# Second attention of a fused transformer block: another order of work within a step, and maximum, bias and exponentials for two heads at a time

## The chip, the cores and the metric

The kernel runs on one NeuronCore of a Trainium2 chip. The core has a matrix engine (TensorE, PE in the profile), a vector engine (VectorE, DVE), a scalar engine for functions (ScalarE, ACT), a general engine (GpSimd, POOL) and a sync engine (SyncE, SP) that here only issues DMAs. The metric is the time of one execution on the device in microseconds (us); lower is better.

## The reference, cut to what matters

The reference applies four layers to x of 16 batches x 128 rows x 256: a cross attention, a feed-forward with ternary weights, a second cross attention, and a second feed-forward. The change touches only the second cross attention:

```python
x = x + _L1_xattn_ref(_layernorm(x, axis=-1), ctx_2048, Wq, Wk, Wv, Wo, q_norm_w, k_norm_w, pos, itok)

# 16 query heads of 128, 4 key/value heads; keys: 128 context rows and the 128 rows themselves
q = rms_norm(draft @ Wq.T, q_norm_w)          # 16 heads
k = rms_norm(kv_in @ Wk.T, k_norm_w)          # 4 heads, 256 keys
v = kv_in @ Wv.T
q, k = rope(q, draft_pos), rope(k, full_pos)
scores = einsum('bhqd,bhkd->bhqk', q, repeat(k, 4)) * HD ** -0.5
attn = softmax(scores) @ repeat(v, 4)
return attn.reshape(...) @ Wo.T
```

## The kernel before, in words

The program is a sequence of parts: preparation, first attention, feed-forward, **second attention (`part_c`)**, feed-forward. A barrier stands between them. Only `part_c` changes.

`part_c` works on 64 **units**: a unit u is one of 16 batches and one of 4 key/value heads with its 4 query heads. It is a software pipeline written out by hand. Every engine runs `for s in range(STEPS)`, and in step s it works on several units at once: unit s-4 is projected (PROJ), s-6 is scored (SCORE), the probabilities of s-7 are made (PROBS), s-9 is multiplied with the values (ATTEND), s-10 with the output weights (OUT). Within a step each engine does its pieces in the order in which they stand in the code, and waits on counting semaphores (`wait_ge`) for pieces of other engines. There is no scheduler: the order in the text is the order on the engine. The names of the pieces, with the lines of the kernel before:

- PE: keys and values of s-4 (L1457), queries of s-4 (L1466), scores of s-6 (L1477), attention of s-9 (L1487), output of s-10 (L1499). All matmuls are done in three passes of float16 halves (high x high, high x low, low x high), so values are split into a high part and a low part.
- ACT: squares of keys with their sums (L1303) and of queries (L1345), the high part of v (L1307), logarithm and exponential that make the factor r of the RMS norm (L1315, L1320), the high part of the probabilities `p_hi` (L1327), the high part of the attention result `a_hi` (L1352), and the exponentials of the scores (L1358), written back into PSUM with their sum. L1334 and L1337 serve a layer norm once per batch.
- DVE: low parts of the probabilities `lows` (L1369), `a_lo` (L1376), the scaled sum `part` and its reciprocal `share` (L1382, L1391), the keys times r and the cos and sin tables `k_cs` (L1405), `v_lo` (L1409), the same for queries without r `q_cs` (L1419), the row maximum of the scores (L1434), the small `bias` = -maximum x r (L1438). Per batch: L1387, L1395, L1415, L1428 (the normed rows y).
- POOL: sums the rotated halves and splits them for keys (`k_rot`, `k_hi`, `k_lo`: L1252, L1256, L1258) and for queries (L1285, L1288, L1290), makes in three of four steps one piece of the next batch's tables (L1267), and per batch splits y (L1278, L1280).
- SP: issues transposing DMAs: high and low probabilities (L1211), queries and keys together (L1225), y (L1231).

PSUM has one bank for queries, one for keys and values, two pairs of banks for scores (so every second unit uses the same pair, with all four heads), one for the attention result and one for the output. All small tiles of SBUF live in one large tensor; the profile calls them all `arena`.

Of the kernel before, what the change touches and what calls it, by code (L numbers as in the profile page):

```python
# [21 lines left out]
ALU = mybir.AluOpType  # L22
ACT = mybir.ActivationFunctionType
# [1106 lines left out]
def part_c(core):  # L1130
# [10 lines left out]
    ROWS, HALVES, Y_TURN, PROJ, QK_TURN, SCORE, PROBS, LOWS, ATTEND, OUT = 1, 2, 3, 4, 5, 6, 7, 8, 9, 10  # L1141
# [45 lines left out]
    r_q = lambda u: r[:, (u + 1) % 8, 0:SHARE]  # L1187
# [21 lines left out]
    def sync(eng):  # L1209
# [5 lines left out]
        for s in range(STEPS):  # L1215
            u = unit(s, LOWS)
            if u is not None:
                eng.wait_ge(S["p_lo"], u + 1)
                probs_turn(u, 1)
            u = unit(s, QK_TURN)  # L1220
            if u is not None:

                eng.wait_ge(S["q_lo"], u + 1)
                wait(eng, S["scores"], u - 1)
                eng.dma_start_transpose(qk_t[:, u % 2, :, :], qk_hl[:, u % 2, :]).then_inc(qk_turned[u % 2], 16)  # L1225
            b = batch(s, Y_TURN)
# [7 lines left out]
            if u is not None:  # L1234

                eng.wait_ge(S["p_hi"], u + 1)
                wait(eng, S["attn"], u - 1)
                probs_turn(u, 0)

    def pool(eng):  # L1240
# [5 lines left out]
        for s in range(STEPS):  # L1246
            u = unit(s, PROJ)
            if u is not None:

                eng.wait_ge(S["k_cs"], u + 1)  # L1250
                wait(eng, S["k_lo"], u)
                eng.tensor_tensor(straight(k_rot[:, :, :]), straight(k_cs[:, 0, :, :]), swapped(k_cs[:, 1, :, :]),  # L1252
                                  ALU.add).then_inc(S["k_rot"], 1)
                eng.wait_ge(S["k_rot"], u + 1)
                wait(eng, qk_turned[u % 2], 16 * (u // 2))
                eng.tensor_copy(k_hl(u, 0), flat(k_rot[:, :, :])).then_inc(S["k_hi"], 1)  # L1256
                eng.wait_ge(S["k_hi"], u + 1)
                eng.tensor_tensor(k_hl(u, 1), flat(k_rot[:, :, :]), k_hl(u, 0), ALU.subtract).then_inc(S["k_lo"], 1)  # L1258
# [22 lines left out]
            if u is not None:  # L1281

                eng.wait_ge(S["q_cs"], u + 1)
                wait(eng, S["q_lo"], u)
                eng.tensor_tensor(straight(q_rot[:, :, :]), straight(q_cs[:, 0, :, :]), swapped(q_cs[:, 1, :, :]),  # L1285
                                  ALU.add).then_inc(S["q_rot"], 1)
                eng.wait_ge(S["q_rot"], u + 1)
                eng.tensor_copy(q_hl(u, 0), flat(q_rot[:, :, :])).then_inc(S["q_hi"], 1)  # L1288
                eng.wait_ge(S["q_hi"], u + 1)
                eng.tensor_tensor(q_hl(u, 1), flat(q_rot[:, :, :]), q_hl(u, 0), ALU.subtract).then_inc(S["q_lo"], 1)  # L1290

    def scalar(eng):
        eng.preload_act_table_set("natural_log_exp_and_others")
        eng.wait_ge(S["eps"], 2)
        for s in range(STEPS):
            u = unit(s, PROJ)
            if u is not None:

                eng.wait_ge(S["kv"], u + 1)
                wait(eng, S["ss_k"], u)  # L1300
                wait(eng, S["r"], 2 * (u - 1))
# [3 lines left out]
                last.then_inc(S["ss_k"], 1)  # L1305
                wait(eng, S["attn"], u - 7)
                eng.activation(v[:, u % 8, 0, :, :], kv_view[:, :, 1, :], ACT.Copy).then_inc(S["v_hi"], 1)  # L1307
            u = s - PROJ
            if 0 <= u <= TOTAL:

                cols = slice(0 if u else SHARE, SHARE + 2 if u < TOTAL else SHARE)
                eng.wait_ge(S["ss_k"], min(u + 1, TOTAL))
                wait(eng, S["ss_q"], u)
                wait(eng, S["r"], 2 * u)
                eng.activation(log_ms[:, cols], sums[:, u % 2, cols], ACT.Ln, scale=1.0 / HEAD_DIM, bias=eps[:, 1:2])\  # L1315
                   .then_inc(S["r"], 1)
                eng.wait_ge(S["r"], 2 * u + 1)
                wait(eng, S["bias"], u - 8)
                wait(eng, S["k_cs"], u - 7)
                eng.activation(r[:, u % 8, cols], log_ms[:, cols], ACT.Exp, scale=-0.5).then_inc(S["r"], 1)  # L1320
            u = unit(s, PROBS)
            if u is not None:
                eng.wait_ge(S["share"], 2 * (u + 1))
                eng.wait_ge(S["exps"], u + 1)
                wait(eng, p_turned[u % 2], 32 * (u // 2))
                for h in range(SHARE):
                    last = eng.activation(p_hl[:, u % 2, 0, h, :], s_banks(u)[:, h, :], ACT.Copy,  # L1327
                                          scale=share[:, u % 2, h:h + 1])
                last.then_inc(S["p_hi"], 1)
# [8 lines left out]
            u = unit(s, PROJ)  # L1338
            if u is not None:

                wait(eng, S["ss_q"], u)
                wait(eng, S["r"], 2 * u)
                eng.wait_ge(S["q_cs"], u + 1)
                for h in range(SHARE):
                    last = eng.activation(junk[:, h, :], Q_BANK[:, P * h:P * h + P], ACT.Square,  # L1345
                                          accum_out=sums[:, (u + 1) % 2, h:h + 1])
                last.then_inc(S["ss_q"], 1)
            u = unit(s, ATTEND)
            if u is not None:
                eng.wait_ge(S["attn"], u + 1)  # L1350
                wait(eng, S["o"], u - 1)
                eng.activation(a_t[:, u % 2, 0, :], A_BANK, ACT.Copy, scale=A_SCALE).then_inc(S["a_hi"], 1)  # L1352
            u = unit(s, SCORE)
            if u is not None:
                eng.wait_ge(S["bias"], u + 1)
# [7 lines left out]
    def vector(eng):  # L1363
        for s in range(STEPS + 1):
            u = unit(s, LOWS)
            if u is not None:
                eng.wait_ge(S["p_hi"], u + 1)
                for h in range(SHARE):
                    last = eng.scalar_tensor_tensor(p_hl[:, u % 2, 1, h, :], s_banks(u)[:, h, :],  # L1369
                                                    share[:, u % 2, h:h + 1], p_hl[:, u % 2, 0, h, :],  # L1370
                                                    ALU.mult, ALU.subtract)
                last.then_inc(S["p_lo"], 1)
            u = unit(s, OUT)
            if u is not None:
# [3 lines left out]
            u = unit(s, PROBS)  # L1378
            if u is not None:

                eng.wait_ge(S["exps"], u + 1)
                eng.tensor_scalar(part[:, u % 2, :], total[:, u % 2, :], 1.0 / P_SCALE, None, ALU.mult)\  # L1382
                   .then_inc(S["share"], 1)
# [5 lines left out]
            if u is not None:  # L1389
                eng.wait_ge(S["share"], 2 * u + 1)  # L1390
                eng.reciprocal(share[:, u % 2, :], part[:, u % 2, :]).then_inc(S["share"], 1)  # L1391
# [4 lines left out]
            u = unit(s, PROJ)  # L1396
            if u is not None:

                bu = u // GROUPS
                eng.wait_ge(S["r"], 2 * (u + 1))  # L1400
                eng.wait_ge(S["v_hi"], u + 1)
                eng.wait_ge(S["tables"], bu + 1)
                wait(eng, S["k_rot"], u)
                for n in range(2):
                    last = eng.scalar_tensor_tensor(  # L1405
                        k_cs[:, :, n, :], kv_view[:, n, 0, :].unsqueeze(1).broadcast_to([P, 2, HEAD_DIM]), r_k(u, n),
                        turn["k"][:, bu % 2, :, n, :], ALU.mult, ALU.mult)
# [8 lines left out]
            if u is not None:  # L1416
                eng.wait_ge(S["q"], u + 1)
                wait(eng, S["q_rot"], u)
                eng.tensor_tensor(  # L1419
                    q_cs[:, :, :, :],  # L1420
                    Q_BANK.rearrange("p (h d) -> p h d", h=SHARE).unsqueeze(1).broadcast_to([P, 2, SHARE, HEAD_DIM]),
                    turn["q"][:, bu % 2, :, :].unsqueeze(2).broadcast_to([P, 2, SHARE, HEAD_DIM]), ALU.mult)\
                   .then_inc(S["q_cs"], 1)
# [6 lines left out]
            u = unit(s, SCORE)  # L1430
            if u is not None:
                eng.wait_ge(S["scores"], u + 1)
                wait(eng, S["bias"], u - 1)
                eng.tensor_reduce(top[:, u % 2, :], s_banks(u), AX.X, ALU.max).then_inc(S["top"], 1)  # L1434
                eng.wait_ge(S["top"], u + 1)
                eng.wait_ge(S["r"], 2 * (u + 2))
# [7 lines left out]
    def tensor(eng):  # L1444
        for s in range(STEPS):
            u = unit(s, PROJ)
            if u is not None:
                b, g = u // GROUPS, u % GROUPS
                wait(eng, S["v_lo"], u)
                for row in range(2):  # L1450
                    if row and g == 0:
                        eng.wait_ge(y_turned[b % 2], 16 * (b // 2 + 1))
# [127 lines left out]
```

## Time and profile before

| | |
|---|---|
| median of 3 runs | 930.38 us (923.13 to 936.96) |
| the profiled execution | 921.24 us |
| its span | 919.5 us |
| busy in the span: PE, DVE, ACT, POOL | 699.6, 754.6, 657.2, 463.9 us |
| `part_c` (first table load L1293 at 303.87 us, last work L1387 at 838.27 us) | about 535 us |
| mean granted TensorE clock | 0.944 of full |

`part_c` is 58% of the span. Within it no engine is busy all the time: in the 20 us from 520 to 540 us DVE was busy 17.08, ACT 17.11, PE 16.78 and POOL 13.05 us. So the profile has to be read by what each engine waits for within one step. A row of the timeline gives the start and the duration of an instruction (or of xN like ones), its line, what it writes and reads, and in brackets how long the engine was idle before it and what ended that. Instructions of one engine overlap slightly: the next one can start some hundredths of a microsecond before the record of the last one ends.

### The profile page before, as it was taken

How to read it: one execution, taken by the hardware profiler on the slowest of the kernel's cores; microseconds unless marked ns; L12 is line 12 of the kernel's file. 1: busy time of each engine (PE TensorE's matmuls, PEld its weight loads, DVE VectorE, ACT ScalarE, POOL GpSimd, SP SyncE). 2: the span in 40 equal slices, each digit the busy share in tenths (PEclk: the TensorE clock that was granted, in tenths of full speed). 3: DMA queues.
4: the chain of work that ended last, by engine and by line, in shares of the span. 5: the costliest groups of instructions: out<-in, count | busy, mean ns of one | idle time of the engine just before them, and what ended most of it. 6: DMA issues, size and time to landing. Idle time of an engine off the chain costs nothing. (4 is left out here: it accounts for less than half of the span.)

```text
span 919.5 us, 16815 instructions
## 1 busy us (share of the span) xinstructions
PE 699.6 (76%) x4627; PEld 419.5 (46%) x4627; DVE 754.6 (82%) x1826; ACT 657.2 (71%) x2174; POOL 463.9 (50%) x637
## 2 busy tenths in 40 slices
PE   0194898886476667988988898898889879875776
PEld 0161333332133344655655566565556556543343
DVE  7776689984898378888888888888898888885996
ACT  1665877874597378887888888888888888882552
POOL 1500111122466487666667766666776666631453
PEclk9995899999799789999999999999999999997997
DMA  8204445542145147776676776767776777761255
GB/s 296 118 1 121 126 143 161 155 124 89 25 94 100 36 92 124 121 117 129 109 121 117 126 121 122 117 114 124 122 118 121 127 116 121 116 136 33 44 101 123
DMA packets 321999, 103.91 MB, mean 113 GB/s; under 512 B 286932, under 2 KB 321142, under 8 KB 321654
## 3 DMA queue, kind: packets, MB, share of 16 engines
q1 hardware_dynamic: 321910, 102.89, 55.8%
q8 instruction: 35, 0.57, 0.3%
q14 instruction: 54, 0.44, 0.2%
HBM read 22.10 MB, written 6.29 MB: 31 GB/s over the span
## 5 line engine op out<-in xcount | busy, mean ns | idle before, releaser
L1358 ACT ACTIVATE psum<-psum,arena 128x256 f32<-128x256 f32 x256 | 137.7, 540 | 22.5 <-DVE arena L1438 22.3
L1477 PE MATMUL psum<-arena 128*128 128x256 f16 x768 | 95.3, 274 | 32.3 <-DVE arena L1369 30.7
L1252 POOL TENSOR_TENSOR arena<-arena 128x256 f32<-128x256 f32 x64 | 46.7, 730 | 142.0 <-DVE arena L1405 142.0
L1345 ACT ACTIVATE arena<-psum 128x128 f32<-128x128 f32 x256 | 67.3, 278 | 65.1 <-DVE arena L1419 65.1
L1466 PE MATMUL psum<-wq_t,arena 128*128 128x512 f16 x384 | 102.6, 407 | 6.3 <-ACT arena L1345 3.2
L1369 DVE SCALAR_TENSOR_TENSOR arena<-psum,arena 128x256 f16<-128x256 f32 x256 | 105.4, 469 | 1.6 <-ACT arena L1327 1.6
L1477 PEld LDWEIGHTS psum<-arena 128*128 128x128 f16 x768 | 72.9, 99 | 66.1 <-issue 50.7
L1405 DVE SCALAR_TENSOR_TENSOR arena<-psum,arena 128x256 f32<-128x256 f32 x128 | 56.1, 480 | 54.0 <-ACT arena L1320 54.0
L1327 ACT ACTIVATE arena<-psum,arena 128x256 f16<-128x256 f32 x256 | 99.2, 469 | 1.1 <-DVE arena L1391 1.1
L1487 PE MATMUL psum<-arena 128*128 128x512 f16 x384 | 93.3, 379 | 3.6 <-DVE arena L1376 3.6
L1499 PE MATMUL psum<-wo_t,arena 128*128 128x256 f16 x768 | 94.3, 273 | 0.1
L1457 PE MATMUL psum<-wkv_t,arena 128*128 128x256 f16 x384 | 56.5, 287 | 40.8 <-DMA arena<-arena 40.8
L1499 PEld LDWEIGHTS psum<-wo_t,arena 128*128 128x128 f16 x768 | 75.1, 98 | 22.5 <-DVE arena L1376 0.4
L1285 POOL TENSOR_TENSOR arena<-arena 128x512 f32<-128x512 f32 x64 | 81.0, 1266 | 0.0
L1434 DVE TENSOR_REDUCE arena<-psum 128x4 f32<-128x1024 f32 x64 | 77.7, 1214 | 1.1 <-PE psum L1477 1.1
L1419 DVE TENSOR_TENSOR arena<-psum,arena 128x1024 f32<-128x1024 f32 x64 | 77.5, 1210 | 0.0
L358 ACT ACTIVATE arena<-psum 128x1024 f32<-128x1024 f32 x64 | 65.0, 1017 | 15.8 <-PE psum L484 15.6
L1290 POOL TENSOR_TENSOR arena<-arena 128x512 f16<-128x512 f32 x64 | 69.7, 1089 | 5.1
L343 POOL TENSOR_TENSOR arena<-arena 128x256 f32<-128x256 f32 x16 | 11.9, 745 | 116.5 <-DVE arena L422 116.5
L515 PE MATMUL psum<-arena 128*32 128x256 f32 x512 | 68.9, 391 | 1.9 <-ACT arena L358 1.7
L1457 PEld LDWEIGHTS psum<-wkv_t,arena 128*128 128x128 f16 x384 | 37.7, 102 | 50.5 <-DMA arena<-arena 45.3
L1466 PEld LDWEIGHTS psum<-wq_t,arena 128*128 128x128 f16 x384 | 37.3, 104 | 51.2 <-ACT arena L1345 14.9
(189 smaller groups left out, 1712.6 us busy)
## 6 DMA issues: line engine op xcount, KB each, us to landing
arena<-split_scratch SPq DMA_DIRECT2D x96, 64.0 KB, 2.7
arena<-arena SPq DMA_TRANSPOSE x272, 3.2
arena<-in_x SPq DMA_DIRECT2D x32, 128.0 KB, 2.3
split_scratch<-arena SPq DMA_DIRECT2D x32, 128.0 KB, 1.8
arena<-in_L_ffn_w SPq DMA_DIRECT2D x2, 1024.0 KB, 6.8
x_rows<-in_L_xattn_Wq SPq DMA_DIRECT2D x1, 2048.0 KB, 13.5
ctx_t<-in_L_xattn_Wo SPq DMA_DIRECT2D x1, 2048.0 KB, 11.7
arena<-in_ctx SPq DMA_DIRECT2D x16, 128.0 KB, 2.2
```

Of the source, the lines that this page charges most:

```text
L1285: eng.tensor_tensor(straight(q_rot[:, :, :]), straight(q_cs[:, 0, :, :]), swapped(q_cs[:, 1, :, :]), ALU.add).then_inc(S["q_rot"], 1)
L1290: eng.tensor_tensor(q_hl(u, 1), flat(q_rot[:, :, :]), q_hl(u, 0), ALU.subtract).then_inc(S["q_lo"], 1)
L1327: last = eng.activation(p_hl[:, u % 2, 0, h, :], s_banks(u)[:, h, :], ACT.Copy, scale=share[:, u % 2, h:h + 1])
L1358: last = eng.activation(s_banks(u)[:, h, :], s_banks(u)[:, h, :], ACT.Exp, bias=bias[:, u % 2, h:h + 1], scale=r_q(u)[:, h:h + 1], accum_o ...
L1369: last = eng.scalar_tensor_tensor(p_hl[:, u % 2, 1, h, :], s_banks(u)[:, h, :], share[:, u % 2, h:h + 1], p_hl[:, u % 2, 0, h, :], ALU.mul ...
L1419: eng.tensor_tensor(q_cs[:, :, :, :], Q_BANK.rearrange("p (h d) -> p h d", h=SHARE).unsqueeze(1).broadcast_to([P, 2, SHARE, HEAD_DIM]), tu ...
L1434: eng.tensor_reduce(top[:, u % 2, :], s_banks(u), AX.X, ALU.max).then_inc(S["top"], 1)
L1457: mm = eng.matmul(KV_BANK[:, KEYS * row:KEYS * row + KEYS], x_t, c.wkv_t[:, w, k, g, :, :].rearrange("p a d -> p (a d)"), start=(n == 0), ...
L1466: mm = eng.matmul(Q_BANK, y_t[:, b % 2, x, k, :], c.wq_t[:, w, k, SHARE * P * g:SHARE * P * g + SHARE * P], start=(n == 0), stop=(n == 5))
L1477: mm = eng.matmul(s_banks(u)[:, h, :], q_head(u, q, h), k_keys(u, k), start=(n == 0), stop=(n == 2))
L1487: mm = eng.matmul(A_BANK, v[:, u % 8, x, k, :], p_t[:, u % 2, w, :, k, :], start=(n == 0), stop=(n == 5))
L1499: mm = eng.matmul(O_BANK, a_t[:, u % 2, a, P * h:P * h + P], c.wo_t[:, w, SHARE * g + h, :], start=(g == 0 and h == 0 and n == 0), stop=(g ...
```

## The change: another order in each step, and halves of a unit

- **Order on PE**: queries are projected before keys and values. The scores of a unit are signalled twice, after two heads and after four.
- **Order on ACT**: `a_hi` (now one step later in the pipeline's count, at the start of the step), `p_hi`, squares of queries, squares of keys, the logarithm, v high, the exponential for r, the layer norm's two, and the exponentials of the scores last, with a wait for `bias` before heads 0-1 and another before heads 2-3. r of queries and keys of one unit are made together (before, queries one unit ahead).
- **Order on DVE**: `part`, `share`, `q_cs`, `a_lo`, `lows` of two heads, maximum and bias of heads 0-1, maximum and bias of heads 2-3, `k_cs`, `v_lo`, `lows` of the other two heads, and then what a batch needs. The low parts are made in the same step as the high parts.
- **Order on POOL**: queries first, then keys. The low part of the queries waits for both biases of this step (`wait(eng, S["bias"], 2 * (u - (SCORE - PROJ) + 1))`).
- **Order on SP**: the transpose of y is issued a step earlier (in the step in which it is split); that of queries and keys also waits for `k_lo`.

The number of maximum reductions and bias instructions doubles to 128 each, on half the columns. Nothing else is added or removed.

```diff
-    ROWS, HALVES, Y_TURN, PROJ, QK_TURN, SCORE, PROBS, LOWS, ATTEND, OUT = 1, 2, 3, 4, 5, 6, 7, 8, 9, 10
+    ROWS, HALVES, PROJ, QK_TURN, SCORE, PROBS, LOWS, ATTEND, OUT = 1, 2, 4, 5, 6, 7, 8, 9, 10
...
-            b = batch(s, Y_TURN)
+            b = batch(s, HALVES)
...
     def vector(eng):
+        def lows(u, half):
+            eng.wait_ge(S["p_hi"], 2 * u + half + 1)
+            for h in range(2 * half, 2 * half + 2):
...
+                for half in range(2):
+                    pair = slice(2 * half, 2 * half + 2)
+                    eng.wait_ge(S["scores"], 2 * u + half + 1)
+                    eng.tensor_reduce(top[:, u % 2, pair], s_banks(u)[:, pair, :], AX.X, ALU.max).then_inc(S["top"], 1)
+                    eng.wait_ge(S["top"], 2 * u + half + 1)
+                    eng.scalar_tensor_tensor(bias[:, u % 2, pair], top[:, u % 2, pair], -1.0, r_q(u)[:, pair],
+                                             ALU.mult, ALU.mult).then_inc(S["bias"], 1)
...
-                eng.tensor_reduce(top[:, u % 2, :], s_banks(u), AX.X, ALU.max).then_inc(S["top"], 1)
...
     def scalar(eng):
                 for h in range(SHARE):
+                    if h % 2 == 0:
+                        eng.wait_ge(S["bias"], 2 * u + h // 2 + 1)
                     last = eng.activation(s_banks(u)[:, h, :], s_banks(u)[:, h, :], ACT.Exp,
...
     def pool(eng):
+                wait(eng, S["bias"], 2 * (u - (SCORE - PROJ) + 1))
                 eng.tensor_tensor(q_hl(u, 1), flat(q_rot[:, :, :]), q_hl(u, 0), ALU.subtract).then_inc(S["q_lo"], 1)
```

DVE, one step in the middle of `part_c`, before: the queue begins a step with the low parts, and `k_cs` (L1405) and `q_cs` (L1419) stand behind one another.

```order
L1369 SCALAR_TENSOR_TENSOR arena<-psum,arena 128x256 [waits c_p_hi]
L1369 SCALAR_TENSOR_TENSOR arena<-psum,arena 128x256 x3
L1376 SCALAR_TENSOR_TENSOR arena<-psum,arena 128x512 [waits c_a_hi]
L1382 TENSOR_SCALAR arena<-arena 128x4 [waits c_exps]
L1391 RECIPROCAL arena<-arena 128x4 [waits c_share]
L1405 SCALAR_TENSOR_TENSOR arena<-psum,arena 128x2x128 [waits c_tables,c_k_rot,c_v_hi,c_r]
L1405 SCALAR_TENSOR_TENSOR arena<-psum,arena 128x2x128
L1409 TENSOR_TENSOR arena<-psum,arena 128x256
L1419 TENSOR_TENSOR arena<-psum,arena 128x1024 [waits c_q_rot,c_q]
L1434 TENSOR_REDUCE arena<-psum 128x4 [waits c_bias,c_scores]
L1438 SCALAR_TENSOR_TENSOR arena<-arena 128x4 [waits c_exps,c_r,c_top]
```

DVE, the same place in the changed kernel. Ahead of these rows stand `part`, `share` and `q_cs` (its L1373, L1376, L1382).

```order
L1390 SCALAR_TENSOR_TENSOR arena<-psum,arena 128x512 [waits c_a_hi]
L1363 SCALAR_TENSOR_TENSOR arena<-psum,arena 128x256 [waits c_p_hi]
L1363 SCALAR_TENSOR_TENSOR arena<-psum,arena 128x256
L1401 TENSOR_REDUCE arena<-psum 128x2 [waits c_scores,c_exps,c_r]
L1403 SCALAR_TENSOR_TENSOR arena<-arena 128x2 [waits c_top]
L1401 TENSOR_REDUCE arena<-psum 128x2 [waits c_scores]
L1403 SCALAR_TENSOR_TENSOR arena<-arena 128x2 [waits c_top]
L1412 SCALAR_TENSOR_TENSOR arena<-psum,arena 128x2x128 [waits c_k_rot,c_v_hi,c_r]
L1412 SCALAR_TENSOR_TENSOR arena<-psum,arena 128x2x128
L1416 TENSOR_TENSOR arena<-psum,arena 128x256
L1363 SCALAR_TENSOR_TENSOR arena<-psum,arena 128x256 [waits c_p_hi]
L1363 SCALAR_TENSOR_TENSOR arena<-psum,arena 128x256
```

The maximum and bias now stand between the two halves of the low parts, and five instructions lie between `q_cs` and the first maximum where none lay before; `k_cs` comes behind the biases.

ACT, one step before, from the squares of the keys to the exponentials of the scores:

```order
L1303 ACTIVATE arena<-psum 128x128 [waits c_r,c_ss_k,c_kv]
L1303 ACTIVATE arena<-psum 128x128
L1307 ACTIVATE arena<-psum 128x256 [waits c_attn]
L1315 ACTIVATE arena<-arena 128x6 [waits c_r,c_ss_q,c_ss_k]
L1320 ACTIVATE arena<-arena 128x6 [waits c_k_cs,c_bias,c_r]
L1327 ACTIVATE arena<-psum,arena 128x256 [waits c_p_turned0,c_exps,c_share]
L1327 ACTIVATE arena<-psum,arena 128x256 x3
L1345 ACTIVATE arena<-psum 128x128 [waits c_q_cs,c_r,c_ss_q]
L1345 ACTIVATE arena<-psum 128x128 x3
L1352 ACTIVATE arena<-psum 128x512 [waits c_o,c_attn]
L1358 ACTIVATE psum,arena<-psum,arena 128x256 [waits c_share,c_bias]
L1358 ACTIVATE psum,arena<-psum,arena 128x256 x3
```

ACT, one step of the changed kernel, from `a_hi` on (the exponentials of the scores, its L1354, follow):

```order
L1302 ACTIVATE arena<-psum 128x512 [waits c_o,c_attn]
L1309 ACTIVATE arena<-psum,arena 128x256 [waits c_p_turned1,c_share,c_exps]
L1309 ACTIVATE arena<-psum,arena 128x256 x3
L1320 ACTIVATE arena<-psum 128x128 [waits c_q_cs,c_ss_q,c_r]
L1320 ACTIVATE arena<-psum 128x128 x3
L1326 ACTIVATE arena<-psum 128x128 [waits c_ss_k,c_kv]
L1326 ACTIVATE arena<-psum 128x128
L1332 ACTIVATE arena<-arena 128x6 [waits c_r,c_ss_k,c_ss_q]
L1335 ACTIVATE arena<-psum 128x256 [waits c_attn]
L1339 ACTIVATE arena<-arena 128x6 [waits c_k_cs,c_bias,c_r]
```

Before, the probabilities followed r; now they come first, ahead of all squares, and the exponential of r stands right ahead of the exponentials of the scores.

POOL, one step before in which a table is made and y is split:

```order
L1252 TENSOR_TENSOR arena<-arena 128x256 [waits c_k_lo,c_k_cs]
L1256 CAST arena<-arena 128x256 [waits c_qk_turned0,c_k_rot]
L1258 TENSOR_TENSOR arena<-arena 128x256 [waits c_k_hi]
L1267 TENSOR_TENSOR arena<-trig,norm 128x2x128 [waits c_k_cs,c_q_cs]
L1278 CAST arena<-arena 128x256 [waits c_y_turned1,c_y]
L1280 TENSOR_TENSOR arena<-arena 128x256 [waits c_y_hi]
L1285 TENSOR_TENSOR arena<-arena 128x512 [waits c_q_lo,c_q_cs]
```

POOL, the same step of the changed kernel:

```order
L1253 TENSOR_TENSOR arena<-arena 128x512 [waits c_q_lo,c_q_cs]
L1257 CAST arena<-arena 128x512 [waits c_qk_turned0,c_q_rot]
L1266 TENSOR_TENSOR arena<-trig,norm 128x2x128 [waits c_k_cs,c_q_cs]
L1277 CAST arena<-arena 128x256 [waits c_y_turned1,c_y]
L1279 TENSOR_TENSOR arena<-arena 128x256 [waits c_y_hi]
L1284 TENSOR_TENSOR arena<-arena 128x512 [waits c_bias,c_q_hi]
L1287 TENSOR_TENSOR arena<-arena 128x256 [waits c_k_lo,c_k_cs]
```

The queries are first now, the table and the split of y stand ahead of the query's low part, and that low part waits for the biases.

## Rows read from the trace of the kernel before

**Rows 1.** One line's instructions, L1434: duration min/median/max, first and last start.

```profile
L1434 DVE TENSOR_REDUCE arena<-psum x64: 1210/1214/1225, 324.7 to 822.2; 128x4 f32<-128x1024 f32 x64
```

**Rows 2.** Timeline of DVE, 516.5 to 528 us, one step and the next's start.

```profile
518.71 1.65 DVE L1369 SCALAR_TENSOR_TENSOR arena<-psum,arena 128x256 f16<-128x256 f32 x4
520.28 0.67 DVE L1376 SCALAR_TENSOR_TENSOR arena<-psum,arena 128x512 f16<-128x512 f32 x1
521.18 0.23 DVE L1382 TENSOR_SCALAR arena<-arena 128x4 f32<-128x4 f32 x1 [0.23 <-ACT psum L1358]
...
522.40 0.88 DVE L1405 SCALAR_TENSOR_TENSOR arena<-psum,arena 128x256 f32<-128x256 f32 x2 [0.78 <-ACT arena L1320]
...
523.52 1.21 DVE L1419 TENSOR_TENSOR arena<-psum,arena 128x1024 f32<-128x1024 f32 x1
524.65 1.21 DVE L1434 TENSOR_REDUCE arena<-psum 128x4 f32<-128x1024 f32 x1
525.90 1.29 DVE L1438 SCALAR_TENSOR_TENSOR arena<-arena 128x4 f32<-128x4 f32 x1
```

**Rows 3.** Timeline of ACT in the same stretch.

```profile
517.34 0.28 ACT L1345 ACTIVATE arena<-psum 128x128 f32<-128x128 f32 x1 [1.03 <-DVE arena L1419]
...
518.35 0.61 ACT L1352 ACTIVATE arena<-psum 128x512 f16<-128x512 f32 x1
518.83 0.57 ACT L1358 ACTIVATE psum<-psum,arena 128x256 f32<-128x256 f32 x1
...
521.00 0.32 ACT L1303 ACTIVATE arena<-psum 128x128 f32<-128x128 f32 x1
...
522.27 1.55 ACT L1327 ACTIVATE arena<-psum,arena 128x256 f16<-128x256 f32 x4
524.85 0.28 ACT L1345 ACTIVATE arena<-psum 128x128 f32<-128x128 f32 x1 [1.03 <-DVE arena L1419]
```

**Rows 4.** Groups of instructions by line: busy us, mean ns | idle before, who ended it.

```profile
L1358 ACT ACTIVATE psum<-psum,arena 128x256 f32<-128x256 f32 x256 | 137.7, 540 | 22.5 <-DVE arena L1438 22.3
...
L1457 PE MATMUL psum<-wkv_t,arena 128*128 128x256 f16 x384 | 56.5, 287 | 40.8 <-DMA arena<-arena 40.8
...
L1438 DVE SCALAR_TENSOR_TENSOR arena<-arena 128x4 f32<-128x4 f32 x64 | 43.6, 682 | 2.2
```

**Rows 5.** Timeline of POOL in the same stretch as rows 2.

```profile
523.35 0.73 POOL L1252 TENSOR_TENSOR arena<-arena 128x256 f32<-128x256 f32 x1 [0.80 <-DVE arena L1405]
...
525.22 0.72 POOL L1267 TENSOR_TENSOR arena<-trig,norm 128x256 f32<-128x256 f32 x1
525.91 1.26 POOL L1285 TENSOR_TENSOR arena<-arena 128x512 f32<-128x512 f32 x1
527.23 0.61 POOL L1288 CAST arena<-arena 128x512 f16<-128x512 f32 x1
527.92 1.09 POOL L1290 TENSOR_TENSOR arena<-arena 128x512 f16<-128x512 f32 x1
```

**Rows 6.** Single lines of DVE: duration min/median/max of all their instructions.

```profile
L1438 DVE SCALAR_TENSOR_TENSOR arena<-arena x64: 164/572/1287, 326.0 to 823.4; 128x4 f32<-128x4 f32 x64
L1382 DVE TENSOR_SCALAR arena<-arena x64: 169/171/709, 328.6 to 826.3; 128x4 f32<-128x4 f32 x64
L1428 DVE TENSOR_SCALAR arena<-x_rows,arena x16: 414/758/842, 305.7 to 764.6; 128x256 f32<-128x256 f32 x16
L830 DVE TENSOR_REDUCE arena<-arena x64: 402/644/1212, 232.8 to 907.3; 128x1 f32<-128x256 f32 x32, 128x1 f32<-128x1024 f32 x16, 128x1 f32<-128x704 f32 x16
```

**Rows 7.** Timeline of PE in the same stretch.

```profile
523.11 1.47 PE L1499 MATMUL psum<-wo_t,arena 128*128 128x256 f16 x12
524.42 0.82 PE L1457 MATMUL psum<-wkv_t,ctx_t 128*128 128x256 f16 x6
```

**Rows 8.** The query and key transposes, L1225: issue, then time to landing.

```profile
L1225 SPq DMA_TRANSPOSE arena<-arena x64: 1414/1492/2625, 318.7 to 816.7; - x64
...
DMA to landing us min/median/max: 3.7/3.9/5.8
```

More of the change, by code:

```diff
@@ L1305, in scalar @@
                 last.then_inc(S["ss_k"], 1)
+                eng.wait_ge(S["ss_q"], u + 1)
+                eng.wait_ge(S["ss_k"], u + 1)
+                wait(eng, S["r"], 2 * u)
+                eng.activation(log_ms[:, :], sums[:, u % 2, :], ACT.Ln, scale=1.0 / HEAD_DIM, bias=eps[:, 1:2])\
+                   .then_inc(S["r"], 1)
                 wait(eng, S["attn"], u - 7)
                 eng.activation(v[:, u % 8, 0, :, :], kv_view[:, :, 1, :], ACT.Copy).then_inc(S["v_hi"], 1)
[L1308 to L1316, printed above, removed]
                 eng.wait_ge(S["r"], 2 * u + 1)
-                wait(eng, S["bias"], u - 8)
+                wait(eng, S["bias"], 2 * (u - 7))
                 wait(eng, S["k_cs"], u - 7)
[L1320 to L1329, printed above, removed]
+                eng.activation(r[:, u % 8, :], log_ms[:, :], ACT.Exp, scale=-0.5).then_inc(S["r"], 1)
             b = batch(s, ROWS)
@@ L1377, in vector @@
                                          ALU.subtract).then_inc(S["a_lo"], 1)
[L1378 to L1383, printed above, removed]
+            if probs is not None:
+                lows(probs, 0)
+            if score is not None:
+                u = score
+                eng.wait_ge(S["r"], 2 * (u + 1))
+                wait(eng, S["exps"], u - 1)
+                for half in range(2):
[5 more added lines that the diff above has]
+                                             ALU.mult, ALU.mult).then_inc(S["bias"], 1)
+            if proj is not None:
+                u, b = proj, proj // GROUPS
+                eng.wait_ge(S["r"], 2 * (u + 1))
+                eng.wait_ge(S["v_hi"], u + 1)
+                wait(eng, S["k_rot"], u)
+                for n in range(2):
+                    last = eng.scalar_tensor_tensor(
+                        k_cs[:, :, n, :], kv_view[:, n, 0, :].unsqueeze(1).broadcast_to([P, 2, HEAD_DIM]), r_k(u, n),
+                        turn["k"][:, b % 2, :, n, :], ALU.mult, ALU.mult)
+                last.then_inc(S["k_cs"], 1)
+                eng.tensor_tensor(v[:, u % 8, 1, :, :], kv_view[:, :, 1, :], v[:, u % 8, 0, :, :], ALU.subtract)\
+                   .then_inc(S["v_lo"], 1)
+            if probs is not None:
+                lows(probs, 1)
             b = batch(s, LAST)
@@ L1448, in tensor @@
                 b, g = u // GROUPS, u % GROUPS
+                if g == 0:
+                    eng.wait_ge(y_turned[b % 2], 16 * (b // 2 + 1))
+                wait(eng, S["ss_q"], u)
+                n = 0
+                for k in range(2):
+                    for x, w in PASSES:
+                        mm = eng.matmul(Q_BANK, y_t[:, b % 2, x, k, :],
+                                        c.wq_t[:, w, k, SHARE * P * g:SHARE * P * g + SHARE * P],
+                                        start=(n == 0), stop=(n == 5))
+                        n += 1
+                mm.then_inc(S["q"], 1)
                 wait(eng, S["v_lo"], u)
                 for row in range(2):
-                    if row and g == 0:
-                        eng.wait_ge(y_turned[b % 2], 16 * (b // 2 + 1))
                     n = 0
```

158 lines of the change are left out of this document (68 added, 90 removed).

## The prediction, made before the change was timed

> **What bounds the kernel now.** I read the views in this order: the page's groups for what is waited for, the single lines for their spread, and then the timeline of one step engine by engine, because all engines are about 80 to 90% busy in this part and no total tells which one is late.
>
> The part makes 64 steps. The maximum reduction runs once a step, from 324.7 to 822.2 us [rows 1]: 497.5 / 63 = **7.90 us a step**. That is the number the change has to move.
>
> No engine fills 7.90 us. The step is a ring through two engines, and the reader can walk it. ACT starts the exponentials at 518.83, is through at 521.00, makes r by 522.27 [rows 3]. DVE has waited 0.78 us for r and starts k_cs at 522.40, then v_lo, then q_cs at 523.52, which ends at 524.73 [rows 2]. ACT has waited 1.03 us for that and starts the query squares at 524.85 [rows 3]. So 518.83 to 524.85 is 6.02 us; then come the squares (517.34 to 518.35, 1.01) and a_hi (518.35 to 518.83, 0.48), and the exponentials could start again: 6.02 + 1.01 + 0.48 = 7.51. On top, the exponentials wait for the bias, 22.3 us in all [rows 4], 0.35 a step. 7.51 + 0.35 = 7.86, the measured step within 0.04. Everything on the ring is serial between two engines that each idle meanwhile.
>
> Why is the bias late? It writes 4 columns and takes 164 ns at best but 572 in the median and 1287 at worst [rows 6]. The timeline shows it: the bias of 525.90 lasts 1.29, to 527.19, while POOL's sum lasts from 525.91 to 527.17 [rows 2, 5]. It ends when POOL's instruction ends. The Trainium skill has the rule for this (SBUF — State Buffer, section Who interferes with whom): a DVE instruction with two SBUF inputs and a GpSimd one that reads SBUF exclude each other for their whole length. These rows agree; the sum below comes out of the rows alone or with the rule, as shown there.
>
> **The change, part by part.** Let x be the time since DVE starts `part` in a step. An instruction's successor starts 0.08 us before the record ends (523.52 + 1.21 against 524.65 [rows 2]).
>
> DVE's new queue, without any exclusion: part and share, 0.20 + 0.10 = 0.30 (part's record is 0.17 to 0.23 [rows 2, 6], the reciprocal has the same four columns and waits for it); q_cs 1.13 (523.52 to 524.65); a_lo 0.67 - 0.08 = 0.59; the four low parts 1.57 (518.71 to 520.28), now as two pairs of 0.785; k_cs and v_lo 1.12 (522.40 to 523.52) [rows 2]. **The halved maximum** is not in the trace. 1024 columns take 1.21 [rows 1] and 256 columns 0.40 [rows 6], so 512 lie on the line between at 0.67; the bounds are 0.61 (half of 1.21) and 0.81 (twice 0.40). With 0.03 until its bias starts I take 0.70 each, 1.41 together, where one took 1.25 (524.65 to 525.90). Two biases at best cost 2 x 0.09. Sum: 0.30 + 1.13 + 0.59 + 1.57 + 1.12 + 1.41 + 0.18 = **6.30**.
>
> Per batch, that is per four steps, three instructions of 256 columns and one tiny one come to it; three of 0.40 less the overlap, and 0.25 for the tiny one and its wait: 1.2, or **0.30** a step.
>
> *Exclusion.* q_cs ends at x = 0.30 + 1.21 = 1.51; POOL starts the query sum 0.07 later as it does now behind k_cs (523.28 to 523.35), the high part 1.32 later (525.91 to 527.23), and the table, in three of four steps, about 0.57 later, until 4.2 (1.58 + 1.32 + 0.57 + 0.72 = 4.19) [rows 2, 5]. DVE reaches the first bias at 0.30 + 1.13 + 0.59 + 0.785 + 0.70 = 3.51. So it lasts until 4.2, 0.7 in place of 0.16: 0.54 lost in three of four steps, 0.41 a step. The second bias comes near 4.85, when POOL waits for it by the new wait, so it costs nothing more, except in the step that splits y, in which POOL still works until 5.3 (4.2 and a split like the keys', 1.87 - 0.80 [rows 5]): 0.3, or 0.08 a step. The y instruction is lengthened as now (758 against 414 ns [rows 6]), 0.09 a step. `part` was alone on its memory port and took 171 ns, with one of 709 [rows 6]; now it meets POOL's key work. Bounds 0 and 0.54; I take 0.10, since POOL's key sum ends near 6.95, just where the next `part` begins. Together **0.68**.
>
> DVE therefore needs 6.30 + 0.30 + 0.68 = **7.28 us a step**, and does not idle if nothing else is later. Those things:
>
> - ACT. share is ready at x = 0.38; a_hi is done by then, since it runs while DVE makes the share. p_hi starts at 0.42, takes 1.43 (1.55 less the last one's drain), squares 1.01, then key squares, logarithm, v and r 1.27 as now (521.00 to 522.27) [rows 3]: 4.13. The first bias is there at 4.25, the second near 5.1, the second pair of exponentials needs it at 5.34. The exponentials take 2.17 plus 0.2 until their sum is out: 6.6. DVE comes for it at 6.9 or later. ACT idles 0.3 a step; the two old waits of 0.78 and 1.03 are gone, since q_cs now runs under p_hi, and r under the maximum and bias.
> - PE. One of its five pieces, which have the same number of columns, takes 1.31 (523.11 to 524.42 [rows 7]), five 6.5. Attention starts behind a_lo at 2.1, then output and next queries until 6.1; keys and values start behind v_lo at 6.2, scores until 8.8, that is 1.5 of the next step, and the maximum asks for them at 2.8. Margin 1.3 us. The transpose of y leaves a step earlier, so the 40.8 us that PE waits for it [rows 4] end; they are 0.64 a step off the ring, and I count nothing for them.
> - DMA and SP. k_lo is finished at about 8.1, that is 0.8 of the next step; the low probabilities' issue ends about there. The query and key transpose takes 1.5 to issue and lands 3.9 after (5.8 at worst) [rows 8]: 6.3, and the scores begin at 7.4. Margin 1.1. The y transpose waits on the issuing queue until 5.3 and holds the high probabilities behind it for 3.5 us; they are needed a step and a half later.
> - POOL works 1.34 + 0.57 + 1.13 for queries, 1.87 for keys (523.35 to 525.22) and 0.8 for tables and y [rows 5], 5.7 of 7.28.
>
> **Sum.** 7.90 - 7.28 = 0.62 a step; over some 62 steps at full depth 38 us. Filling and draining keep their chains, nothing counted (bounds -3 to +3). The profiled execution took 921.24, so 883; the runs' median 930.38 lies 9 above that execution, and the same distance gives **892 us**.
>
> **Rule against row.** By the row alone, a bias instruction costs 682 ns in the mean (43.6 us over 64 [rows 4]), and twice as many would lose 2 x 0.52 = 1.04 a step in place of my 0.49: DVE 7.83, a gain of 4 us. By the skill's rule only the overlap with a POOL instruction that reads SBUF counts, and the new wait keeps POOL quiet for the second bias: 7.28. This is the first rival.
>
> **Rivals.**
>
> 1. *The exclusions eat the gain.* They cost as much per instruction as now, or PE and DVE step on each other by some tenths. 7.6 to 7.85 a step: 912 to 927. For it: the spread up to 1287 ns. Against: the overlaps worked out above. Chance 0.17.
> 2. *Fewer exclusions than I count*: DVE at 6.30 + 0.30 + 0.3 and ACT's 6.6 as next bound, 6.9 a step, 62 us less: 868. It needs the table to end before the first bias or the bias to get the port first. Chance 0.10.
> 3. *The ring turns into another.* DVE, ACT and PE now all have little slack. If the scores, or r, come 0.5 to 0.7 us after DVE has reached them, which is 1.8 later than I place the scores and 0.8 later than I place r, the step is 7.8 to 8: 924 to 936. Chance 0.08.
> 4. *Slower: the transpose becomes the ring.* The query's low part now waits for the bias, then POOL's 3.1 us, then SP, then the landing, then scores, maximum, and the bias of two units later. With 3.9 to land this is 3.1 + 0.1 + 1.5 + 3.9 + 1.3 + 0.7 + 0.2 = 10.8 for two steps, against 14.6. It sets the step from a landing of 7.7 us on and makes it longer than now from 8.9; at 9.6 it would be 16.5, or 8.25 a step, 0.35 x 62 = 22 us more: 952. The slowest landing seen is 5.8 [rows 8], so this needs the three transposes of a step to queue behind one another. Chance 0.05.
>
> My forecast has 0.60, with its own range 7.1 to 7.5, 881 to 906. **Range**: to 7.65 on the high side, where half of the first rival is in, 915; to 6.95 on the low side, 871. That leaves out 0.2.
>
> Two per cent of the median is 18.6 us, about as little as a comparison can tell. Below 911.8: the forecast, rival 2, and a little under half of rival 1, less some for what my walk does not see: 0.78. Rival 3 and the rest of rival 1: 0.17. Slower: 0.05.
>
> **What would show it.** The maximum's spacing at 7.2 to 7.4, DVE busy 97% or more of a step with no wait over 0.3. The first bias near 700 ns in three steps of four, the second near 164. The exponentials wait for bias by 0.1 to 0.2. No wait of PE for the transpose of y. Wrong would be: DVE waiting for scores (PE is then the ring, or the transpose ahead of it), k_cs waiting for r by over 0.3 (ACT's chain is longer than 4.1), `part` at 500 ns (the key work of POOL falls on it in each step).

## The result: slower, by a wait that comes once in four steps

The changed kernel takes **945.27 us** (median of 10 runs, 940.71 to 954.85), the kernel before 929.94 in the same comparison: ratio **1.016**, 95% interval 1.012 to 1.021. I had forecast 892 us, 871 to 915. The profiled execution has a span of 941.6 us and a mean granted clock of 0.913, where it was 0.944.

The maximum reduction of the changed kernel, answering to [rows 1] (128 instructions now, two a step; duration min/median/max, first and last start):

```profile
L1401 DVE TENSOR_REDUCE arena<-psum x128: 675/680/692, 326.2 to 843.7; 128x2 f32<-128x512 f32 x128
```

The last one is the second half of its unit, 0.8 us behind the first half, so from the first unit's maximum to the last one's there are 516.7 us, and a step takes (842.9 - 326.2) / 63 = **8.20 us**, not 7.28. A half takes 0.68 us, as interpolated.

The page's groups of the changed kernel, answering to [rows 4]: the two largest waits are new.

```profile
L1499 PE MATMUL psum<-wo_t,arena 128*128 128x256 f16 x768 | 111.5, 303 | 55.3 <-DVE x_rows L1423 55.2
...
L1382 DVE TENSOR_TENSOR arena<-psum,arena 128x1024 f32<-128x1024 f32 x64 | 78.4, 1225 | 73.7 <-PE psum L1454 73.7
```

L1423 is the addition of a batch's output to x. It runs 16 times, is 0.41 us long, and PE waited for it 15 times for 55.2 us. The wait of PE for the transpose of y (40.8 us in [rows 4]) has gone from the list except for 6.7 us at the start of the part.

One batch on DVE (timeline, start, duration, idle before): its four steps begin, with `part` (L1373), at 500.27, 507.19, 514.39 and 522.09, the next batch at 534.29. The first three take 6.92, 7.20 and 7.70 us, much as the walk had it. The fourth takes 12.20:

```profile
500.27 0.16 DVE L1373 TENSOR_SCALAR arena<-arena 128x4 f32<-128x4 f32 x1
...
507.19 0.14 DVE L1373 TENSOR_SCALAR arena<-arena 128x4 f32<-128x4 f32 x1
...
510.70 0.71 DVE L1403 SCALAR_TENSOR_TENSOR arena<-arena 128x2 f32<-128x2 f32 x1
511.34 0.68 DVE L1401 TENSOR_REDUCE arena<-psum 128x2 f32<-128x512 f32 x1
512.05 0.16 DVE L1403 SCALAR_TENSOR_TENSOR arena<-arena 128x2 f32<-128x2 f32 x1
...
514.39 0.39 DVE L1373 TENSOR_SCALAR arena<-arena 128x4 f32<-128x4 f32 x1
...
521.75 0.41 DVE L1423 SCALAR_TENSOR_TENSOR x_rows<-psum,x_rows 128x256 f32<-128x256 f32 x1
522.09 0.25 DVE L1373 TENSOR_SCALAR arena<-arena 128x4 f32<-128x4 f32 x1
522.37 0.18 DVE L1376 RECIPROCAL arena<-arena 128x4 f32<-128x4 f32 x1
527.68 1.22 DVE L1382 TENSOR_TENSOR arena<-psum,arena 128x1024 f32<-128x1024 f32 x1 [5.13 <-PE psum L1454]
...
534.29 0.16 DVE L1373 TENSOR_SCALAR arena<-arena 128x4 f32<-128x4 f32 x1
```

PE in the same stretch:

```profile
516.89 1.46 PE L1487 MATMUL psum<-arena 128*128 128x512 f16 x6 [0.67 <-DVE arena L1390]
522.31 2.72 PE L1499 MATMUL psum<-wo_t,arena 128*128 128x256 f16 x12 [3.96 <-DVE x_rows L1423]
524.82 2.76 PE L1454 MATMUL psum<-wq_t,arena 128*128 128x512 f16 x6
527.38 1.04 PE L1465 MATMUL psum<-wkv_t,ctx_t 128*128 128x256 f16 x6
```

There is one output bank. The first output matmul of a batch (L1499, g = 0) waits until the last batch's sum has been read from it (`wait(eng, S["out"], b)`), and DVE reads it in that very step. In the kernel before, that read stood behind `part`, in the middle of DVE's step, and ended 1.5 us before PE came to the output (rows of its trace):

```profile
513.74 0.42 DVE L1387 SCALAR_TENSOR_TENSOR x_rows<-psum,x_rows 128x256 f32<-128x256 f32 x1
...
515.62 1.47 PE L1499 MATMUL psum<-wo_t,arena 128*128 128x256 f16 x12
```

Now it is the last piece of the step, ahead of the next `part`. PE finishes the attention at 518.35 and then idles until 522.31. Behind the waiting matmul stand the next queries, for which DVE waits 5.13 us and ACT behind it. And the two pieces of PE that follow take 2.51 and 2.56 us in place of 1.31. The granted clock was 1.00 from 516 to 520 us and 0.50 from 522.3 to 527.4 us: after the idle stretch TensorE runs at its lower level, 1.2 GHz. The wait is paid twice.

### The profile page after: what moved, and what is told of

It reads as the page before. It is cut to its first block and busy times, and to the rows that moved or that the text cites. A ratio compares the mean times of both kernels' runs of the same rounds, so it can differ in the third digit from the quotient of the medians.

```text
span 941.6 us, 16896 instructions
## 1 busy us (share of the span) xinstructions
PE 718.0 (76%) x4627; PEld 429.8 (46%) x4627; DVE 760.0 (81%) x1954; ACT 656.0 (70%) x2172; POOL 466.8 (50%) x637
## 5 line engine op out<-in xcount | busy, mean ns | idle before, releaser
L1499 PE MATMUL psum<-wo_t,arena 128*128 128x256 f16 x768 | 111.5, 303 | 55.3 <-DVE x_rows L1423 55.2
L1354 ACT ACTIVATE psum<-psum,arena 128x256 f32<-128x256 f32 x256 | 136.4, 533 | 6.3 <-DVE arena L1403 6.0
L1382 DVE TENSOR_TENSOR arena<-psum,arena 128x1024 f32<-128x1024 f32 x64 | 78.4, 1225 | 73.7 <-PE psum L1454 73.7
L1499 PEld LDWEIGHTS psum<-wo_t,arena 128*128 128x128 f16 x768 | 81.2, 107 | 88.4 <-issue 62.3
L1454 PE MATMUL psum<-wq_t,arena 128*128 128x512 f16 x384 | 109.8, 429 | 11.8 <-DMA arena<-arena 6.7
L1363 DVE SCALAR_TENSOR_TENSOR arena<-psum,arena 128x256 f16<-128x256 f32 x256 | 110.7, 474 | 0.6 <-ACT arena L1309 0.6
L1401 DVE TENSOR_REDUCE arena<-psum 128x2 f32<-128x512 f32 x128 | 87.0, 680 | 0.3 <-PE psum L1476 0.3
L1476 PEld LDWEIGHTS psum<-arena 128*128 128x128 f16 x768 | 74.9, 98 | 11.7 <-DMA arena<-arena 1.6
L343 POOL TENSOR_TENSOR arena<-arena 128x256 f32<-128x256 f32 x16 | 12.0, 747 | 116.7 <-DVE arena L422 116.7
L1454 PEld LDWEIGHTS psum<-wq_t,arena 128*128 128x128 f16 x384 | 41.2, 109 | 55.7 <-issue 23.4
L1465 PE MATMUL psum<-wkv_t,ctx_t 128*128 128x256 f16 x384 | 55.4, 283 | 6.8 <-DVE arena L1416 6.8
L1487 PEld LDWEIGHTS psum<-arena 128*128 128x128 f16 x384 | 34.9, 97 | 53.4 <-issue 21.7
L1320 ACT ACTIVATION_READ_ACCUMULATOR arena<-psum 128x1 f32 x256 | 59.2, 231 | 0.0
```

The costliest lines, as they stand in the source:

```text
L1382: eng.tensor_tensor(q_cs[:, :, :, :], Q_BANK.rearrange("p (h d) -> p h d", h=SHARE).unsqueeze(1).broadcast_to([P, 2, SHARE, HEAD_DIM]), tu ...
L1401: eng.tensor_reduce(top[:, u % 2, pair], s_banks(u)[:, pair, :], AX.X, ALU.max).then_inc(S["top"], 1)
L1454: mm = eng.matmul(Q_BANK, y_t[:, b % 2, x, k, :], c.wq_t[:, w, k, SHARE * P * g:SHARE * P * g + SHARE * P], start=(n == 0), stop=(n == 5))
L1476: mm = eng.matmul(s_banks(u)[:, h, :], q_head(u, q, h), k_keys(u, k), start=(n == 0), stop=(n == 2))
L1487: mm = eng.matmul(A_BANK, v[:, u % 8, x, k, :], p_t[:, u % 2, w, :, k, :], start=(n == 0), stop=(n == 5))
L1499: mm = eng.matmul(O_BANK, a_t[:, u % 2, a, P * h:P * h + P], c.wo_t[:, w, SHARE * g + h, :], start=(g == 0 and h == 0 and n == 0), stop=(g ...
```

## Experiments

Ratios are to the kernel before, run on the same chip beside each; brackets are 95% intervals. Two theories: **A**, the wait for the one output bank, with the clock behind it; **B**, PE as such has too little slack, and L1423 is only where that shows.

**1. The addition early in the step.**

```diff
 (vector: behind the reciprocal of share, ahead of q_cs)
+            b = batch(s, LAST)
+            if b is not None:
+                eng.wait_ge(S["o"], GROUPS * (b + 1))
+                eng.scalar_tensor_tensor(c.x_rows[:, b, :], O_BANK, ..., c.x_rows[:, b, :], ALU.mult, ALU.add)...
 (and away from behind lows(probs, 1))
```

> The changed kernel, in which the once-per-batch addition of the output to x (L1423) stands right behind the reciprocal of share on DVE, ahead of q_cs, and no longer at the end of the step. Theory A (the loss is one wait per batch: the first output matmul of the next batch waits for this addition, because there is one output bank): PE's wait of 55.2 us for L1423 and DVE's of 73.7 us for the queries vanish, the step falls from 8.2 to 7.2 to 7.4 us, 875 to 900 us in all. Theory B (PE itself, at the lower clock or with too little slack, sets the step, and L1423 is only where the wait shows): the wait moves to another instruction, DVE still idles some 4 us a batch, time 930 to 945 us.

Measured: **875.47 us, 0.9465 [0.9375, 0.9554]**. Moving 16 instructions of 0.4 us turns +1.6% into -5.4%: 70 us between the medians. From the first maximum to the last one there are 446.5 us here, 516.7 in the changed kernel, so all of it lies within `part_c`. PE's wait for the addition and DVE's for the queries are gone; from 400 to 700 us DVE is busy 295 of 300 us at a granted clock of 1.00:

```profile
400.00:700.00 300.00, 283.38 (x2010) 190.78 (x2009) 295.00 (x669) 275.82 (x1193) 229.16 (x305) 1.00 0.77 134
```

(Busy us of PE, weight loads, DVE, ACT, POOL; clock; DMA share; GB/s.) Theory A. PE was busy for 283 of these 300 us, and DVE never waited for it there.

**2. The addition in the middle**, behind the second bias (same lines, another place).

> The changed kernel with the same addition in the middle of DVE's step, behind the second bias, about 4.9 us after the step's start. PE then stands idle for some 1.9 us a batch instead of 4. Theory A, if only the order counts: the next queries come about 0.35 us after DVE reaches q_cs, 5 to 8 us more than with the early addition. If the wait also costs the clock: PE runs the next ten or so matmuls at 1.2 GHz, 2.5 us more a batch, 25 to 45 us more than with the early addition. Theory B: no difference to the changed kernel, 940 us.

Measured: 901.98 us, 0.9701 [0.962, 0.9783], 26.5 us more than with the early place; theory A with the clock. Its PE in two batches, 488 and 518 us:

```profile
488.31 1.47 PE L1499 MATMUL psum<-wo_t,arena 128*128 128x256 f16 x12 [2.07 <-DVE x_rows L1408]
489.62 1.46 PE L1454 MATMUL psum<-wq_t,arena 128*128 128x512 f16 x6
...
514.41 1.46 PE L1487 MATMUL psum<-arena 128*128 128x512 f16 x6 [0.67 <-DVE arena L1390]
517.93 1.84 PE L1499 MATMUL psum<-wo_t,arena 128*128 128x256 f16 x12 [2.07 <-DVE x_rows L1408]
519.56 2.77 PE L1454 MATMUL psum<-wq_t,arena 128*128 128x512 f16 x6
```

After the same 2.07 us of idleness, output and queries take 2.61 us in one batch and 1.63 + 2.56 = 4.19 us in the other. Of the 13 waits of 2.06 or 2.07 us between 346 and 780 us, 8 were followed by slow matmuls and 5 were not. DVE then waits for the queries 2.35 to 2.39 us in a slow batch and 0.71 or 0.72 in the others. So the order costs 0.72 us a batch, some 11 us over 15 batches, and the clock 1.65 us in 8 of the 13, some 13 us: about half each.

**3. The kernel before with its addition last.**

```diff
 (vector, before: behind the bias; away from behind part)
+            b = batch(s, LAST)
+            if b is not None:
+                eng.wait_ge(S["o"], GROUPS * (b + 1)) ...
```

> The kernel before, in which only the addition of the output to x (L1387) moves to the end of DVE's step, behind the bias. Theory A: PE waits for it once a batch here too, some 3.5 us; the keys' projection comes 0.8 us (full clock) to 3.4 us (half clock afterwards) late for ACT's squares, 12 to 54 us more than the kernel before. Theory B: nothing happens, 930 us.

Measured: 965.34 us, **1.0389 [1.0275, 1.0503]**, some 36 us more. The one edit does the harm in the old order as well, with one maximum a unit (waits between 346 and 750 us: who waits for whom, us in total, times, longest):

```profile
PE psum L1499 <- DVE x_rows L1438: 38.2, 11, 3.5
ACT arena L1303 <- PE psum L1457: 27.5, 12, 3.4
```

**4. PE kept busy while it waits.** It waits as long; only the clock is held up.

```diff
-                if g == 0:
+                if g == 0 and b:
+                    eng.wait_ge(S["ss_q"], min(u + 7, TOTAL))
+                    for _ in range(18):
+                        eng.matmul(Q_BANK, c.wo_t[:, 0, 0, 0:P], c.wq_t[:, 0, 0, 0:SHARE * P], start=True, stop=True)
                     wait(eng, S["out"], b)
```

> The changed kernel with the late addition as it is, but PE, before it waits for it once a batch, runs 18 matmuls of 512 columns on constant weights into the query bank, which is free then and overwritten later (18 x 0.216 = 3.9 us, the length of the wait). The result does not depend on them. They shorten no wait. If the loss has a share from the clock (the twelve output and six query matmuls after the wait took 5.1 us in place of 2.6 in the changed kernel, and the middle position too lost 1.8 us a batch where its order explains some 0.3), that share comes back: 2.4 us x 15, some 35 us faster than the changed kernel, 905 to 915 us. If the loss is the order alone: as slow as the changed kernel, 940 to 950 us.

Measured: 921.42 us, 0.9888 [0.9773, 1.0003]: some 24 us faster than the changed kernel by the medians, less than my 35. PE in it:

```profile
520.09 4.05 PE L1498 MATMUL psum<-wq_t,wo_t 128*128 128x512 f16 x18
524.12 1.48 PE L1502 MATMUL psum<-wo_t,arena 128*128 128x256 f16 x12
525.44 1.46 PE L1454 MATMUL psum<-wq_t,arena 128*128 128x512 f16 x6
```

Output and queries are back to 1.32 and 1.29 us, and DVE waits 2.54 us a batch for the queries (33.0 us in 13 waits, 346 to 800 us), where the changed kernel has 4.8 (62.7 in 13). The whole program's time is a blurred measure of this, since the parts ahead of `part_c` took 11 us longer in this profiled execution. Within the part, from the first to the last maximum, there are 485.2 us against 516.7:

```profile
L1401 DVE TENSOR_REDUCE arena<-psum x128: 675/679/691, 337.1 to 823.1; 128x2 f32<-128x512 f32 x128
```

So in the profiled executions about 31 of the 70 us are the clock, near the 35 expected, and the other 39 come with the order alone. The Trainium skill says of this clock that the throttled state is the default and activity releases it (TensorE: Matmul & The Clock Gate, Part 1); this pair of runs agrees: useless work made a kernel 2.5% faster.

**5. One maximum and one bias a unit, with the early addition.**

```diff
-                for half in range(2):
-                    ...
+                eng.wait_ge(S["scores"], 2 * u + 2)
+                eng.tensor_reduce(top[:, u % 2, :], s_banks(u), AX.X, ALU.max).then_inc(S["top"], 2)
+                eng.wait_ge(S["top"], 2 * u + 2)
+                eng.scalar_tensor_tensor(bias[:, u % 2, :], top[:, u % 2, :], -1.0, r_q(u),
+                                         ALU.mult, ALU.mult).then_inc(S["bias"], 2)
```

> The changed kernel with the early addition, and with maximum and bias of a unit done for all four heads at once again (one reduction of 1024 columns and one bias a step; both half signals are given together). If halving the maximum pays: slower than with the early addition, since the exponentials start later. From the walk of a step: the whole reduction ends at 4.04, just before POOL's table does at 4.2, so the bias is ready as early as the first half's was (4.25, because that one is held up by the table until then), and DVE saves 0.25 of overhead and 0.4 to 0.5 of blocked time. Then DVE needs 6.7 us a step, ACT's 6.6 to 6.9 is the bound, and it is 20 to 30 us faster than with the early addition.

Measured: **867.75 us, 0.9341 [0.9274, 0.9408]**, with experiment 10 the best of all runs. The halves gain nothing: without them it is 8 us faster by the medians, though the two intervals just overlap, and the slowest of these four runs (868.67) is below the fastest with halves (871.43). The sign was as worked out, the size a third of it. ACT is now as full as DVE (busy 284 and 282 of the 300 us from 400 to 700), and DVE waits for the exponentials there:

```profile
DVE arena L1373 <- ACT psum L1354: 8.8, 21, 0.5
```

**6. The same in the changed kernel with its late addition.**

> The changed kernel with maximum and bias for all four heads at once, and nothing else; the addition stays last in the step. If the halves are no part of the loss, only the 8 us that they cost with the early addition can come back here, and partly less, since DVE waits for the queries once a batch in any case: 933 to 945 us. If the halves are the cause, the time falls below 925 us.

Measured: 919.47 us, 0.9897 [0.985, 0.9944], 26 us faster than the changed kernel and below 925: by the condition set ahead the halves are a cause too, beside the late addition. PE's wait is still there, but shorter. Two batches:

```profile
480.69 1.47 PE L1497 MATMUL psum<-wo_t,arena 128*128 128x256 f16 x12 [3.09 <-DVE x_rows L1421]
...
511.04 2.72 PE L1497 MATMUL psum<-wo_t,arena 128*128 128x256 f16 x12 [3.10 <-DVE x_rows L1421]
```

I had forgotten that all that DVE does ahead of the addition is part of PE's wait: in this step the halves cost an extra instruction pair and two blocked biases, 0.9 us (3.96 against 3.10). DVE's wait for the queries falls from 62.7 us (13 times, 346 to 800 us) to 47.9 (14 times), 4.8 to 3.4 each; over 15 batches 21 us, and the 8 of experiment 5. Nearly all of the 21 is the clock. In the changed kernel each of the 13 waits was followed by matmuls slowed in part or in full, here 8 of the 14; in the other 6 DVE waited 2.4 to 2.7 us, as long as with the clock held in experiment 4 (2.54).

**7. Without POOL's wait for the biases** (early addition; the one line `wait(eng, S["bias"], ...)` taken out).

> The changed kernel with the early addition, without POOL's wait for the biases ahead of the queries' low part. If the exclusion of DVE's bias and POOL's instructions is what the walk says, the second bias now meets that low part (1.09 us) and is held for up to 0.5 us in most steps, and the first one more often too: DVE 0.2 to 0.5 us a step more, 12 to 30 us slower than with the early addition. If the wait is not worth anything: POOL is earlier, same or a few us faster.

Measured: 886.18 us, 0.9597 [0.9516, 0.9678], 11 us more by the medians, just under the 12 to 30 expected and with overlapping intervals. From the first to the last maximum there are 460.3 us in place of 446.5. The bias instructions show why (this run, then the version with the wait):

```profile
L1407 DVE SCALAR_TENSOR_TENSOR arena<-arena x128: 160/416/724, 328.2 to 789.3; 128x2 f32<-128x2 f32 x128
```

```profile
L1408 DVE SCALAR_TENSOR_TENSOR arena<-arena x128: 160/162/724, 326.6 to 773.9; 128x2 f32<-128x2 f32 x128
```

**8. POOL's table piece behind the queries' low part** (early addition; the block of L1266 moved down).

> The changed kernel with the early addition, and with POOL's table piece behind the queries' low part, so that POOL is quiet when the first bias comes. Exclusion theory: the first bias drops from about 700 to 164 ns in three of four steps, DVE gains 0.4 us a step, until ACT (6.6 to 6.9) bounds it: 15 to 25 us faster than with the early addition. Rival: the time is ACT's by now or the keys' split gets late for the transpose, and nothing is gained or it gets slower.

Measured: 874.39 us, 0.945 [0.9388, 0.9512]: no gain that the runs can tell, where 15 to 25 us were expected. The biases are nearly free, as foretold:

```profile
L1409 DVE SCALAR_TENSOR_TENSOR arena<-arena x128: 160/160/377, 329.3 to 767.7; 128x2 f32<-128x2 f32 x128
...
520.92 0.90 DVE L1438 TENSOR_SCALAR arena<-x_rows,arena 128x256 f32<-128x256 f32 x1
```

But POOL's work is only moved, and meets other instructions of DVE: the normed rows take 0.90 us here, 0.40 in the version with the table early. The reduction's spacing falls by 0.14 us a step (7.09 to 6.95), not by 0.4. The means from 346 to 750 us account for it: two biases a step save 2 x (0.393 - 0.201) = 0.38, the normed rows give back 0.11 a step and `part` 0.09 (0.300 in place of 0.211), which leaves 0.18.

**9. The transpose of y a step later** (early addition; `batch(s, HALVES + 1)`).

> The changed kernel with the early addition and with the transpose of y issued a step later, as in the kernel before. The queries now stand first on PE, so all of PE waits for y: it is issued behind that step's query and key transpose and lands some 3 us later, near 5 to 6 us into step 3 of the batch, where PE wants to begin the next queries at 4.8. Either it is just in time (0 to 5 us slower than with the early addition), or PE idles 1 to 3 us a batch and drops to 1.2 GHz as well, 20 to 50 us slower.

Measured: 895.28 us, 0.969 [0.9619, 0.976], 20 us more. PE waits for it 14 times, up to 2.8 us. This part of the change is worth having, given that the queries stand first on PE.

**10. Whole maximum and late table together.**

> The early addition, one maximum and one bias a unit for all four heads, and the table piece behind the queries' low part. With the whole reduction the bias comes near 4.04, when the table is nearly through, so moving the table gives little more: within 5 us of the version with the whole maximum alone. If DVE is still the bound there: 5 to 15 us faster.

Measured: 866.47 us, 0.9354 [0.9292, 0.9416]: the same as experiment 5.

A version with two output regions used in turn (`O_BANK` is one half of its bank), which would take the wait away without moving anything, was not tried; no run shows what it is worth.

## Why the prediction was wrong

- **What bounds the kernel now** (a ring of 7.51 us between ACT and DVE plus 0.35 for late biases): nothing measured speaks against it, and no run tests it alone; with the addition early, the new order goes below it, to 7.09. Only the reading ahead of it, that all engines are 80 to 90% busy, was wrong for POOL (13.05 of 20 us).
- **DVE's queue of 6.30 us** and the halved maximum at 0.70: right. With the early addition a step without any blocked instruction, from 508.63 to 515.55, took 6.92 us with the statistics of a batch (0.55) in it: 6.37. Between `q_cs` and the first maximum stand three instructions, as the sum had it, not the five of the text ahead of it.
- **Exclusion, 0.68 a step**: right in mechanism, a little too high. The first bias was held to 0.71 in steps with a table, the second ran in 0.16, and in the step that splits y in 0.42. With the early addition biases and `part` lose some 0.5 a step (means 0.393 and 0.211, 346 to 750 us), and the normed rows, counted as lengthened, are not (0.41 in the median). The whole step is 7.09 there, where I had 7.28, and the time 17 us below the forecast of 892.
- **PE, the step that failed.** "Attention starts behind a_lo at 2.1, then output and next queries until 6.1" is true in three steps of four. In the fourth, the output waits for DVE's addition. I counted that instruction only as one of the "three instructions of 256 columns", 0.40 us of DVE's time, and looked neither at where it now stood in the queue nor at who waits for it; its wait is in the code of PE (`wait(eng, S["out"], b)`). With it the sum would have been, by the walk's own terms: attention done at 2.1 + 1.31 = 3.4, addition done near 7.4, so 4 us of idleness; output and queries until 10.0, where DVE asks for the queries at 7.28 + 0.30 = 7.6. That is 2.4 us a batch, 36 us over 15 batches, and alone takes nearly all of the 38 us of gain. Measured with the clock held: 2.54 a batch. Nor did the sum have a term for the clock, which cost another 31 us.
- **The halves.** With the late addition they cost 26 us (experiment 6), with the early one 8. Without them even the late addition gives 0.990 of the time before, so the loss against the kernel before needed both.
- **The rivals.** The third ("the ring turns into another", DVE waiting for something of PE) has the right kind of wait, but I gave it a wrong place (scores), 0.08, and no mechanism. The named slower one, the transposes, did not happen: the query and key transposes land 3.8 us after their issue in the changed kernel, 5.5 at worst. The exclusion rival did not happen either: a bias took 0.39 to 0.40 us in the mean, not 0.68.
- **The mark** "DVE waiting for scores" as a sign of error: DVE did wait for PE, for queries.

## What to carry to other kernels

When an order is changed, walk through the rare step as well as the common one: list every wait of the code whose condition holds only once in n steps, and ask where its releaser now stands in its engine's queue. An instruction for which the old trace shows no waiter is no free instruction; it may just be early enough. And an idle stretch of TensorE can cost a second time, in the slower work behind it: here up to 2.5 us a batch. It does not always: its length alone did not tell, in these traces, which stretch was followed by the lower clock.

## What was not expected of the hardware

- TensorE after 2.07 us of idleness did the next 18 matmuls in 4.19 us in place of 2.61, after 3.96 us in 5.07; 18 useless matmuls in the gap prevented it. But 5 of the 13 waits of 2.07 us, and 6 of the 14 of 3.1 to 3.4 us in experiment 6, were followed by full speed. So it is in the kernel before, once a batch behind the transpose of y: 2.15 us were followed by slow matmuls and 3.26 us were not:

```profile
368.01 0.83 PE L1457 MATMUL psum<-wkv_t,arena 128*128 128x256 f16 x6 [3.26 <-DMA arena<-arena]
...
687.32 1.46 PE L1457 MATMUL psum<-wkv_t,arena 128*128 128x256 f16 x6 [2.15 <-DMA arena<-arena]
```

- The exclusion of a DVE instruction with two SBUF inputs by a GpSimd one (SBUF — State Buffer of the Trainium skill, section Who interferes with whom) holds down to 2 columns: 160 ns alone, up to 725 when blocked. In the changed kernel the bias of 510.70 us ends at 511.41, as POOL's table does (510.67 + 0.73).
